# Expert rows stored in one region per expert during attention, instead of gathered after it

**Trace summary.** How to read it: one execution, slowest core, us unless ns; L and a number is a source line. 1 busy time by engine, 2 the same in 40 slices (tenths; PEclk the granted TensorE clock), 3 DMA queues, 4 the chain that set the end, 5 groups by cost and what they waited for, 6 DMA issues and landing times. The chain is left out here.

```text
span 359.1 us, 6884 instructions
## 1 busy us (share of the span) xinstructions
PE 282.4 (79%) x2281; PEld 205.8 (57%) x2281; DVE 228.5 (64%) x573; ACT 185.6 (52%) x406; POOL 179.7 (50%) x269
## 2 busy tenths in 40 slices
PE   3578799999998999998632549998999997999300
PEld 2134445455555555554331349898989997999300
DVE  5649887888897998883468944444435544454064
ACT  7422667677676766667300144554555545555150
POOL 4120344457565656567510254666776666665321
PEclk9999999999999999999955559999999999999955
DMA  3932232738273733000000011111111111112182
GB/s 91 176 63 66 66 95 65 232 73 245 69 237 74 222 81 108 23 19 0 16 15 16 0 36 24 39 44 47 37 46 39 44 47 43 39 45 38 50 236 89
DMA packets 36243, 26.89 MB, mean 75 GB/s; under 512 B 4088, under 2 KB 31752, under 8 KB 36208
## 3 DMA queue, kind: packets, MB, share of 16 engines
q1 hardware_dynamic: 32368, 20.48, 20.8%
q0 software_dynamic: 2496, 5.12, 5.5%
q10 hardware_dynamic: 1344, 0.86, 1.3%
HBM read 15.41 MB, written 4.67 MB: 56 GB/s over the span
## 5 line engine op out<-in xcount | busy, mean ns | idle before, releaser
L819 DVE TENSOR_REDUCE negm<-psA 128x4 f32<-128x1024 f32 x64 | 78.2, 1223 | 13.9 <-PE psA L1141 12.9
L428 ACT ACTIVATE probs<-psB 128x512 f32<-128x512 f32 x128 | 71.1, 594 | 21.4 <-PE psB L1163 21.0
L700 POOL DMA_INDIRECT y_d<-kd,sca_idx x39 | 43.7, 1120 | 36.2 <-ACT kd L497 30.9
L589 POOL TENSOR_SCALAR_AFFINE_SELECT probs<-probs 128x512 f32<-128x512 f32 x64 | 39.2, 637 | 42.1 <-ACT probs L428 42.1
L1297 PE MATMUL psA<-kd,probs 128*128 128x128 f32 x416 | 54.3, 287 | 4.0 <-issue 3.0
L1297 PEld LDWEIGHTS psA<-kd,probs 128*128 128x128 f32 x416 | 50.8, 200 | 6.4 <-issue 4.4
L1138 PE MATMUL psA<-kd,qs 96*128 96x512 bf16 x128 | 47.4, 394 | 1.5 <-DVE negm L819 1.5
L695 POOL DMA_INDIRECT kd<-h_d,gat_idx x39 | 38.6, 990 | 18.5 <-issue 9.1
L1163 PE MATMUL psB<-qs,kd 98*128 98x256 bf16 x256 | 45.1, 273 | 1.5 <-ACT probs L428 1.0
L1307 PE MATMUL psM<-probs,kd 128*128 128x128 f32 x312 | 41.3, 275 | 0.4 <-ACT kd L497 0.4
L1030 DVE TENSOR_TENSOR kd<-psA,kd 128x512 f32<-128x512 f32 x26 | 18.0, 692 | 33.3 <-PE psA L1297 24.2
(11 more groups left out here) (185 smaller groups left out, 405.9 us busy)
## 6 DMA issues: line engine op xcount, KB each, us to landing
w_sb<-in_L_ffn_experts_w_dram SPq DMA_DIRECT2D x12, 512.0 KB, 4.5
kd<-parts SPq DMA_DIRECT2D x96, 32.0 KB
qs<-parts SPq DMA_DIRECT2D x42, 64.0 KB
mod_sb<-mod_d SPq DMA_DIRECT2D x8, 320.0 KB, 5.1
probs<-y_d SPq DMA_DIRECT2D x8, 256.0 KB, 4.8
h_d<-h SPq DMA_DIRECT2D x8, 128.0 KB, 2.0
out_dram<-probs SPq DMA_DIRECT2D x4, 256.0 KB, 2.3
x_sb<-in_L_attn_x_dram SPq DMA_DIRECT2D x1, 640.0 KB, 9.5
```

Source lines behind the costliest of these rows:

```text
L428: nc.scalar.activation(probs[:, kt, n % PRING], psB[:, kt, :].rearrange("p (h q) -> p h q", h=H2), ACT.Exp).then_inc(s["exped"], 1)
L589: nc.gpsimd.affine_select(out=u, in_=u, compare_op=ALU.is_ge, fill=0.0, base=0, pattern=[[0, 2 * H2], [-sign, P]], channel_multiplier=sign ...
L700: pool.indirect_dma_start(y_d, bass.IndirectOffsetOnAxis(ap=sca_idx[:, n:n + 1], axis=0), ys[:, r], None).then_inc(scattered[r], 16)
L819: nc.vector.tensor_reduce(negm[:, b % 2, :, :, j], psA[:, n % 2].rearrange("p q (h k) -> p q h k", h=H2), AX.X, ALU.max, negate=True).then ...
```

**Timings so far.**

| | before |
|---|---|
| median of 3 runs | 361.76 us (361.61 to 363.14) |
| profiled execution, its own time | 360.85 us |
| span of its profile | 359.1 us |
| TensorE busy | 282.4 us (79%) |
| VectorE busy | 228.5 us (64%) |
| ScalarE busy | 185.6 us (52%) |
| GpSimd busy | 179.7 us (50%) |
| mean granted TensorE clock | 0.921 of full speed |
| DMA | 26.89 MB in 36243 packets |

**Computes.**

```python
x = x + ga * attention(layernorm(x) * (1 + ca) + sa)         # L0_attn_x is (8, 256, 128)
h = layernorm(x) * (1 + cb) + sb
logits = h @ gate                                            # (8, 256, 8)
routing_weights, selected = top_k(logits, 2)
routing_weights = softmax(routing_weights)
g = einsum('bsh,ehi->ebsi', h, w1)                           # w1, w3 (8, 128, 512)
u = einsum('bsh,ehi->ebsi', h, w3)
eo = einsum('ebsi,eih->ebsh', silu(g) * u, w2)               # w2 (8, 512, 128)
x = x + gb * sum over the two selected experts of weight * eo
```

**Change tried.** Every expert gets a region of 2048 + 128 rows in DRAM. A row has 130 words: h2, the number of the row of the result buffer that it goes to, and the routing weight. During the attention SyncE fills all regions with blank rows (18 DMAs, 128 to 1024 rows of 520 bytes each). As each batch gets its top 2, TensorE ranks its rows against those of the batches before, VectorE computes their places, and GpSimd writes them with four indirect DMAs. The counts of the first five batches give at least 13 full tiles, whose list is made at the end of the attention; those 13 tiles run among the remaining drain work of batches 5 to 7, which is handed out over the iterations of the tile loop, and a second list gives the other 26. A tile's rows are then one contiguous DMA from SyncE (five buffers), with no gather, and w2 comes from DRAM per tile and not from a copy in SBUF. ScalarE multiplies by the weight as it evicts a tile's result, so the end only adds the two rows, which it loads with 4 tokens of a partition in a row. TensorE has the transpose of tile n+2 ahead of up of tile n+1, and psG and psU have two buffers and not three.

```diff
+    XRING = 5
+    PAYRING = 3
+    W = C + 2
+    EB = 5
+    NEARLY = -(-(TOPK * L * EB - E * (P - 1)) // P)
+    NLATE = NTILE - NEARLY
+    NDUMMY = E - 1
+    CAP = NTOK + P
+    XROWS = E * CAP + NDUMMY * P
...
-        h2_d = nc.dram_tensor("h2_d", [B * L, C], F32, kind="Internal").ap()
-        y_d = nc.dram_tensor("y_d", [TOPK * NTOK + NTILE * P, C], F32, kind="Internal").ap()
+        xs_d = nc.dram_tensor("xs_d", [XROWS, W], F32, kind="Internal").ap()
+        y_d = nc.dram_tensor("y_d", [TOPK * NTOK + (E + NDUMMY) * P, C], F32, kind="Internal").ap()
...
-        psG, psU = (psA[:, 0, 0, :], psA[:, 1, 0, :], psB[:, 0, :]), (psA[:, 0, 1, :], psA[:, 1, 1, :], psB[:, 1, :])
-        psX, psY = psO[:, 0, 0:P], psM[:, 0:C]
-        psR = psB[:, 1, :]
+        psG, psU = (psA[:, 0, 0, :], psA[:, 1, 0, :]), (psA[:, 0, 1, :], psA[:, 1, 1, :])
+        psX, psY = psB[:, 0, 0:P], psB[:, 1, 0:C]
...
-                sp.dma_start(w2_sb[:, e:e + 2].rearrange("p e k c -> p (e k) c"),
-                             w2[e:e + 2].rearrange("e (k p) c -> p (e k) c", p=P)).then_inc(s["moe_w"], 16)
...
+            def fill_blanks(q):
+                if q == 0:
+                    sp.wait_ge(s["blank_ready"], 2)
+                    sp.dma_start(xs_d[E * CAP:XROWS].rearrange("(n p) w -> p n w", p=P), blank[:, E:]).then_inc(s["blanked"], 16)
+                sp.dma_start(xs_d[0:E * CAP].rearrange("(e q p) w -> q p e w", e=E, p=P)[q], blank[:, 0:E]).then_inc(s["blanked"], 16)
+            def copy_h2(b):
+                sp.wait_ge(s["h2_ready"], b + 1)
+                sp.dma_start(pay[:, b % PAYRING, 1, :, 0:C], pay[:, b % PAYRING, 0, :, 0:C]).then_inc(h2_copied[b % PAYRING], 16)
+            def load_w2(n):
+                if n >= TRING:
+                    sp.wait_ge(s["y_ps"], n - TRING + 1)
+                e = sp.value_load(tile_e[0:1, bass.ds(n, 1)], min_val=0, max_val=E - 1)
+                sp.dma_start(w2_t[:, n % TRING].rearrange("p (k c) -> p k c", c=C),
+                             w2[bass.ds(e, 1)].rearrange("e (k p) c -> p (e k) c", p=P)).then_inc(w2_in[n % TRING], 16)
+            def load_xs(n):
+                if n >= XRING:
+                    sp.wait_ge(scattered[(n - XRING) % TRING], 16 * ((n - XRING) // TRING + 1))
+                row = sp.value_load(tile_row[0:1, bass.ds(n, 1)], min_val=0, max_val=XROWS - P)
+                sp.dma_start(xs[:, n % XRING], xs_d[bass.ds(row, P), :]).then_inc(xs_in[n % XRING], 16)
...
+                if step >= 0:
+                    for q in range(4 * step, min(4 * step + 4, CAP // P)):
+                        fill_blanks(q)
                 if 0 <= step - 3 < B:
-                    a = step - 3
-                    sp.wait_ge(s["h2_ready"], a + 1)
-                    sp.dma_start(h2_d.rearrange("(b t p) c -> b p t c", t=2, p=P)[a], h2[:, a % 2]).then_inc(s[f"h2_stored{a % 2}"], 16)
-            for i in range(2):
-                sp.wait_ge(s[f"h2_stored{i}"], 16 * (B // 2))
+                    copy_h2(step - 3)
+            sp.wait_ge(s["list_ready"], 2)
+            sp.wait_ge(s["scoresB"], 2 * NPAIR * B)
+            for n in range(TRING):
+                load_w2(n)
+            for done, count in xs_put_by(EB):
+                sp.wait_ge(done, count)
+            for n in range(XRING):
+                load_xs(n)
+            copy_h2(B - 2)
+            for n in range(NTILE):
+                if n + TRING < NTILE:
+                    if n + TRING == NEARLY:
+                        sp.wait_ge(s["list_ready"], 4)
+                    load_w2(n + TRING)
+                if n + XRING < NTILE:
+                    if n + XRING == NEARLY:
+                        sp.wait_ge(s["list_ready"], 4)
+                        for done, count in xs_put_by(B):
+                            sp.wait_ge(done, count)
+                    load_xs(n + XRING)
+                if n == 2:
+                    copy_h2(B - 1)
...
-            y_t = y_d[0:TOPK * NTOK].rearrange("(k t p) c -> p k t c", k=TOPK, p=P)
+            y_t = y_d[0:TOPK * NTOK].rearrange("(k p t) c -> p k t c", k=TOPK, p=P)
...
-                nc.scalar.copy(ys[:, r], psY).then_inc(s["y_ready"], 1)
+                act.activation(ys[:, r], psY, ACT.Copy, scale=xs[:, n % XRING, C + 1:C + 2]).then_inc(s["y_ready"], 1)
...
+            def put_rows(b):
+                r = b % PAYRING
+                pool.wait_ge(s["dest_ready"], 3 * b + 3)
+                if b == 0:
+                    pool.wait_ge(s["blanked"], 16 * (CAP // P + 1))
+                for k in range(TOPK):
+                    if k == 1:
+                        pool.wait_ge(h2_copied[r], 16 * (b // PAYRING + 1))
+                    for t in range(2):
+                        pool.indirect_dma_start(xs_d, bass.IndirectOffsetOnAxis(ap=dest[:, b, k, t:t + 1], axis=0),
+                                                pay[:, r, k, t], None).then_inc(xs_put[r], 16)
...
+                    if j == 0 and 0 <= step - 6 <= B - 6:
+                        put_rows(step - 6)
+                    if j == 2 and step == B:
+                        put_rows(3)
+                    if j == 6 and step == B:
+                        put_rows(4)
...
-            def gather(n):
-                r = n % TRING
-                pool.indirect_dma_start(xs[:, r], None, h2_d, bass.IndirectOffsetOnAxis(ap=gat_idx[:, n:n + 1], axis=0)).then_inc(gathered[r], 16)
...
+                pool.indirect_dma_start(y_d, bass.IndirectOffsetOnAxis(ap=xs[:, n % XRING, C:C + 1].bitcast(I32), axis=0), ys[:, r], None).then_inc(scattered[r], 16)
+            pad_term(B - 1)
+            x1_sum(B - 2)
+            ln2_rstd(B - 2)
+            h2_scale(B - 2)
+            h2_shift(B - 2)
             for n in range(NTILE):
-                if n + TRING + 1 < NTILE:
-                    pool.wait_ge(s["xsT_ps"], n + 1)
-                    gather(n + TRING + 1)
+                if n == 2:
+                    ln2_rstd(B - 1)
+                if n == 3:
+                    put_rows(B - 3)
+                if n == 6:
+                    put_rows(B - 2)
+                if n == 8:
+                    put_rows(B - 1)
                 scatter(n)
...
+            def place_rows(b):
+                dve.wait_ge(s["rank_ps"], b + 1)
+                if b >= 2:
+                    dve.wait_ge(s["dest_ready"], 3 * b - 3)
+                nc.vector.tensor_tensor(
+                    picked[:, b % 2], pick[:, :, 2 * b:2 * b + 2],
+                    rank_at(b).rearrange("p (o t e) -> p o t e", o=1, e=E).broadcast_to([P, TOPK, 2, E]), ALU.mult).then_inc(s["rank_read"], 1)
+                nc.vector.tensor_copy(pay[:, b % PAYRING, :, :, C:C + 1].rearrange("p k t o -> p k (t o)").bitcast(I32),
+                                      row_ids[:, :, 2 * b:2 * b + 2]).then_inc(s["dest_ready"], 1)
+                mix(b)
+                dve.wait_ge(s["rank_read"], b + 1)
+                nc.vector.tensor_reduce(dest[:, b], picked[:, b % 2], AX.X, ALU.max).then_inc(s["dest_ready"], 1)
...
+            def up_to(i, rows):
+                list_done(nc.vector.scalar_tensor_tensor(out=whole[:, 0], in0=rows, scalar=1.0 / P, in1=part_tile[:, i], op0=ALU.mult, op1=ALU.add))
+                list_done(nc.vector.tensor_scalar(whole[:, 1], whole[:, 0], ROUND, None, ALU.add))
+                if i == 0:
+                    list_done(nc.vector.tensor_scalar(upto[:, 0, E:], whole[:, 1], -ROUND, None, ALU.add))
+                else:
+                    list_done(nc.vector.scalar_tensor_tensor(out=upto[:, 0, E:], in0=whole[:, 1], scalar=-ROUND, in1=taken[:, 1, 0:E],
+                                                             op0=ALU.add, op1=ALU.subtract))
+                for k in range(3):
+                    d = 1 << k
+                    list_done(nc.vector.tensor_tensor(upto[:, k + 1, E:], upto[:, k, E:], upto[:, k, E - d:2 * E - d], ALU.add))
+            def tile_list(lo, n, to_next):
+                at = slice(lo, lo + n)
+                list_done(nc.vector.tensor_tensor(
+                    passed[:, 0:n], upto[:, 3:4, E:].broadcast_to([1, n, E]),
+                    iota_a[0:1, 0:n].rearrange("p (a o) -> p a o", o=1).broadcast_to([1, n, E]), ALU.is_le))
+                nc.vector.tensor_reduce(list_sum[:, 0, 0:n], passed[:, 0:n], AX.X, ALU.add).then_inc(s["list_steps"], 1)
+                list_count[0] += 1
+                list_done(nc.vector.tensor_tensor(skipped[:, 0:n], passed[:, 0:n], to_next.rearrange("p (o e) -> p o e", o=1).broadcast_to([1, n, E]), ALU.mult))
+                nc.vector.tensor_scalar(tile_e[:, at], list_sum[:, 0, 0:n], float(E - 1), None, ALU.min).then_inc(s["list_ready"], 1)
+                list_done(nc.vector.tensor_reduce(list_sum[:, 1, 0:n], skipped[:, 0:n], AX.X, ALU.add))
+                if lo == 0:
+                    nc.vector.scalar_tensor_tensor(out=tile_row[:, at], in0=iota_a[0:1, 0:n], scalar=float(P), in1=list_sum[:, 1, 0:n],
```

(166 more changed lines are left out.)

364 lines of the change are left out of this document (153 added, 211 removed).

**After the run.** The kernel now needs 9.0% more time.

The changed kernel takes 393.74 us (median of 10 runs, 391.86 to 397.56) against 361.68 us of before on the same chips: 1.090 times as long, 95% interval 1.086 to 1.093. It was forecast to be faster, at 333 us.

The account below looks back on a forecast made before the run. The prediction took TensorE to pace the 39 tiles after a nearly idle gap behind the attention. Its sum was 361.8 - 24 (gap) - 10 (tiles) - 4 (output) + 5 (late batches) + 4 (fills) = 332.8 us, between 322 and 346.

Parts of the forecast that it names:

- the price of the fills: During the attention: 9.5 MB of blanks need 34 us of all DMA engines, share rising to about 0.8, costing 4 us.
- The second half of the same step: In the attention: with the DMA share at about 0.8, the attention's moves come late by 4 us.
- The strongest way to the other side: Blanks and w2 loads crowd the attention operands' queue: 79 us lost against 38 gained, 403 us; chance of slower 0.04.
- Its other half: In the tiles: w2 arrives 1 us late for each tile, part of the 79 us cost of a crowded queue.
- The gap behind the attention: Between attention and tiles: without one-hot inversion and gather, the first transpose starts at 188 and not 211.7, gaining 24 us.
- The pace of the tiles: In the 39 tiles, 3.19 us each: transpose ahead and w2's copy leaving VectorE gain 0.25 us a tile, 10 us.
- The work of the late batches among the tiles: Between the tiles: late batches' work, the second list and tile 13's wait for batch 7's rows cost together 5 us.
- The output: At the end: no weighting and longer loaded pieces gain 4 us, mostly out of the load of 5.48 us.

**Why the prediction was wrong.**

**The main cause.** The forecast was 333 us, and the kernel takes 393.7. It got 9% slower, and not faster, because of the 18 blank fills of the regions, 18,304 rows of 520 bytes that SyncE sends to DRAM during the attention. Added alone to the kernel before, they make it 1.091 times as long (1.089 to 1.094), as much as the whole change (1.090). With five of them in place of 18 the changed kernel is at 1.031, 11 us behind, of which some 5 us lie in the one attention step with these fills. So what the rest of the change gains and loses nearly cancels, where the prediction had a gain of 33 us.

**The step that failed: the price of the fills.** The prediction divided the fills' 9.5 MB by the rate of all DMA engines in the attention (103 GB/s at a busy share of 0.37), which gave 34 us of all engines, a share of about 0.8, and 4 us of delay. The delay is 33 us. Bytes at the average rate were the wrong measure. A packet of the fills took 57 ns where the queue's others took 37, so they need 67 us of all engines. In the kernel with the fills alone the engines were never free from 54 to 90 us: share 1.01, at 159 GB/s, where before 155 GB/s took 0.54. With rows of 512 bytes at multiples of 512 the same number of packets took 30 ns each and the fills cost 5.1% and not 9.1%. So nearly half of their price comes from the row of 130 words, that is from its length or from where it starts. The Trainium skill, "DMA: Bandwidth & Descriptors", section "How a descriptor splits into AXI transactions", says that a descriptor that doesn't start at a multiple of 256 bytes also pays for bytes that it doesn't use; its example of 576 bytes takes 25 beats and not 18. The runs agree in direction. In size they show more, 57 against 30 ns (1.9 times; the page's example, which is of another length and of bytes fetched, 1.4).

**The second half of the same step: who stands behind them.** The delay was set at 4 us for a share that stays under one. With rows of 512 bytes the fills need 35 us of all engines, as much as forecast, and still cost 18.5 us: the step from a share to a delay was wrong by itself. The attention's operands go out on SyncE behind the fills. In the changed kernel four fills held SyncE for 10.7 us, the operands of the batch left 16 us late, and TensorE waited 8.7 us for them at one point. In the kernel with the fills alone it waited 27.9 us in all for moves of this kind, for which the kernel before has no wait, and the last scores came 33.5 us later. With the fills issued by GpSimd and spread out, the changed kernel took 383.18 us (ratio 1.054, against 1.090), so they cost less, but not nothing; how the loss splits between SyncE's order and the engines' time is not shown. The strongest way to the other side that the prediction named, stalls in the attention from a crowded queue, was the right mechanism and near in size (40 us named, as 5 us in each of eight steps; 33 measured, most of it in three steps), and it was given 4 us in the sum and a chance of 0.04. Its other half, w2 coming late for each tile, did not happen: no wait of TensorE in the tiles of the changed kernel is put down to w2.

**The gap behind the attention: right.** The forecast was a gain of 24 us by a start of the tiles soon after the attention, and from the last scores to the first transpose it is 12.2 us in place of 37.9. But this gain is partly paid for in advance. The four indirect writes of a batch hold GpSimd for 5 us, with maskings behind them. Taking them out of the attention, with 5 fills, brought the last scores 10.3 us forward (and, since all 20 then stood alone, the first tile 11.3 us back). The prediction named the maskings that stand behind the writes, but its sum lets the attention end when it did before and counts the writes only in the gap behind it. With 5 fills the last scores come 23.0 us later than before: some 5 us in the one step with the fills, 10.3 by the writes, and about 8 that no run isolates. Most of these 8 fall in the last attention step. There VectorE places batch 4's rows and makes the first tile list for 4.4 us, and by the trace of the kernel without the writes GpSimd and then TensorE wait behind it, 4.0 and 3.2 us.

**The pace of the tiles: wrong.** A gain of 0.25 us a tile was expected, from the transpose ahead and from w2's copy leaving VectorE. The later tiles take 3.23 us each, against 3.13 before, and 3.22 in the kernel before with fills added, where the tiles are unchanged: no gain. The transpose ahead does not help here, it costs: with 5 fills, the old order brings the pace from 3.25 to 2.84 us, which is the gain of the forecast and a little more, and the kernel from 375.2 to 365.1 us. The reason is the five row buffers. A buffer is free when the scatter of its tile has landed, and from the eviction of that tile to the next transpose out of the buffer it takes 5.7 to 7.6 us. The transpose ahead asks for the rows 1.8 us earlier, the time of an up, and leaves only two tiles of 2.79 us in between, 5.6 us. With eight buffers the pace is 2.79 us, with no wait of TensorE in the 25 later tiles, even with the transpose ahead. That the old order keeps its gain with all 18 fills was not tried.

**The work of the late batches among the tiles: too small.** It was set at 5 us with the wait for batch 7's rows, and the first 13 tiles take 14.0 us more than before. Part of it is plain: the second list holds VectorE for 3 us, tile 13 waits 2.5 us for its rows, and after each such pause the matmuls run at half clock for some microseconds (granted clock 0.50 from 275 to 280 us; an up takes 3.1 to 3.6 us and not 1.9). A part stays open: twice VectorE waits 4 to 5 us, and ScalarE with it (4.6 and 3.7 us), for something that the trace calls only another core or an unknown queue (start, us):

```profile
247.51 5.33 another core or an unknown queue
...
266.74 3.94 another core or an unknown queue
```

**The output: half of it.** 4 us were expected. From the end of the last down to the end of the span it is 21.2 us in place of 23.0. The load at its start takes 3.9 us and not 5.5. The weighting is gone, but the multiply that follows (VectorE, timeline of after) takes 0.69 us once and then more than twice as long, while GpSimd adds beside it:

```profile
382.56 0.69 DVE L1195 TENSOR_TENSOR probs<-probs,mod_sb 128x512 f32<-128x512 f32 x1
...
383.34 1.63 POOL L781 TENSOR_TENSOR probs<-probs,x_sb 128x512 f32<-128x512 f32 x1 [7.19 <-DVE probs L1195]
383.89 1.63 DVE L1195 TENSOR_TENSOR probs<-probs,mod_sb 128x512 f32<-128x512 f32 x1
```

**What to carry to other kernels.**

Price added transfers by the packet, from packets of the same row length and alignment, and not by bytes at an average rate; and look at which queue they stand in and what is issued behind them there, since transfers that nobody waits for can hold up those that everybody waits for. A load that is asked for earlier helps only when its buffer is free earlier: add up the time from the last use of a buffer to the next use and compare it with the depth of the ring times the pace. And deepening a ring moves its waits forward in the issuing engine's order, where they can block loads of another kind.

**What the runs showed of the hardware.**

- The same 18,592 added packets took 57 ns each with rows of 520 bytes laid end to end, and 30 ns with rows of 512 bytes (with what they slowed the others counted in).
- A DMA issue on SyncE took about 0.6 us in the free queue; behind fills it took up to 4.5 us, and four fills of 520 KB held SyncE for 7.3 to 10.7 us, and everything behind them in its order. That the queue was full then would fit, but no trace shows it.
- TensorE's granted clock stood at 0.50 from 210 to 230 us in the changed kernel, after waits of 4.7 and 3.4 us for maskings, half of full speed or 1.2 GHz, and the first up of the tiles took 3.64 us for its 16 matmuls; the next took 2.18.
